# Attention stages of a two-layer decoder: four operations moved within a group's instruction streams

### What does this kernel compute?

```python
x = x + _L0_attn_ref(_layernorm(x), Wqkv, bqkv, Wout, bout)       # rotary positions, biases
x = x + _L1_attn_ref(_layernorm(x), W_query, W_key, W_val, W_out) # plain, no biases
x = x + _L1_xattn_ref(_layernorm(x), ctx, ctx, mask, wq, bq, ...)  # masked, biases
# each of them, per sequence and head:
scores = q @ k.T / sqrt(16)
probs = softmax(scores)
out = concat_heads(probs @ v) @ w_out
```

### What was edited?

Four things are moved; no arithmetic is added or dropped.

- TensorE: of the twelve products of the queries of group G+2, three are made ahead of the maximum scores of sequence 1 and nine behind them (all twelve stood behind).
- TensorE: the shift of sequence 1 stands behind four of the six products of the output of sequence 0, where it stood behind all six.
- VectorE: the low part of the normalised activations of group G+2 is taken between the two masked low query parts, where it stood behind both and behind the reciprocal.
- VectorE: the second turn back of the attention output (`turn_back`, 128x256) stands behind three maxima of sequence 1, where it stood ahead of them. ScalarE's and GpSimd's splitting of that output move back with it.

```diff
-def three_pass(pe, out, w_hi, w_lo, m_hi, m_lo, chunks, begins=True, ends=True):
+def three_pass(pe, out, w_hi, w_lo, m_hi, m_lo, chunks, begins=True, ends=True, products=None):
...
+            if products is not None and 3 * k + n not in products:
+                continue
...
# GpSimd
             def half(G, b, parity):
-                if b == 0 and inside(G - 1):
+                if b == 1 and inside(G - 1):
                     out_low((G - 1) * PAIR + 1, 1)
...
# ScalarE
                 piece(G, 1)
-                if inside(G - 1):
-                    out_high((G - 1) * PAIR + 1, G - 1, 1)
...
                     high_k(G + 1, odd)
+                if inside(G - 1):
+                    out_high((G - 1) * PAIR + 1, G - 1, 1)
                 if inside(G):
                     take_rows(G, 1)
...
# VectorE
+            def low_x(w, par):
+
+                lay, n = at(w)
+                lay.norm.dve_low(dve, n, FA, lay.xT_hi[par], lay.xT_lo[par])
...
                         low_q(G + 1, odd, 0)
                         if not at_first(G, -1):
+                            if normed_here(G + 2):
+                                low_x(G + 2, parity)
                             low_q(G + 1, odd, 1)
                     else:
                         low_k(G + 1, odd)
                         low_q(G + 1, odd, 0)
+                        if normed_here(G + 2):
+                            low_x(G + 2, parity)
                         low_q(G + 1, odd, 1)
...
-                if normed_here(G + 2) and not (x_dram is None and at_first(G, -1)):
-                    lay, n = at(G + 2)
-                    lay.norm.dve_low(dve, n, FA, lay.xT_hi[parity], lay.xT_lo[parity])
+                if normed_here(G + 2) and (not inside(G + 1) or x_dram is not None and at_first(G, -1)):
+                    low_x(G + 2, parity)
...
                     divide((G - 1) * PAIR + 1)
-                    turn_back((G - 1) * PAIR + 1, 1)
...
                 maxima(G, 1)
+                if inside(G - 1):
+                    turn_back((G - 1) * PAIR + 1, 1)
...
# TensorE
-            def queries(w, par):
+            def queries(w, par, part=None):
...
+                x, begun = (lay.xT_hi[par], lay.xT_lo[par]), KC + 1
+                if part != 1:
+                    project(FA, lay.wt, WQ, *x, parts=(0,), products=range(begun))
+                if part != 0:
+                    project(FA, lay.wt, WQ, *x, parts=(0,), products=range(begun, 3 * KC))
+                    project(FA, lay.wt, WQ, *x, parts=(1,)).then_inc(q_full, 1)
...
                     values(G + 1, odd)
+                if inside(G) and inside(G + 2):
+                    queries(G + 2, parity, 0)
                 if inside(G):
                     maximum_scores(G, 1)
                 piece(G, 2)
...
                 if inside(G + 2):
-                    queries(G + 2, parity)
+                    queries(G + 2, parity, 1 if inside(G) else None)
...
                 if inside(G - 1):
-                    output(G - 1, 0)
+                    output(G - 1, 0, range(4))
                 if inside(G):
                     shift_scores(G, 1)
...
                 if inside(G - 1):
+                    output(G - 1, 0, range(4, 3 * KC))
                     output(G - 1, 1)
```

More of the change, by code:

```diff
@@ L1443, in weighted_values, with project @@
                     last.then_inc(av_full, 1)
-            def project(bank, wt, cols, hi, lo, parts=range(KC)):
+            def project(bank, wt, cols, hi, lo, parts=range(KC), products=None):
                 for m in parts:
@@ L1449, in project @@
                     last = three_pass(pe, bank[:, m * TOK:(m + 1) * TOK], lambda k: wt.hi[:, k, wcol],
-                                      lambda k: wt.lo[:, k, wcol], lambda k: hi[:, k, :], lambda k: lo[:, k, :], KC)
+                                      lambda k: wt.lo[:, k, wcol], lambda k: hi[:, k, :], lambda k: lo[:, k, :], KC,
+                                      products=products)
                 return last
@@ L1462, in next_transposes @@
                 next_norm.pe_transpose(pe, 0, FA)
-            def queries(w, par):
+            def queries(w, par, part=None):
                 lay, n = at(w)
-                pe.wait_ge(lay.norm.lo_ok, n + 1)
-                if isinstance(n, int) and n == 0:
+                if part != 1:
+                    pe.wait_ge(lay.norm.lo_ok, n + 1)
+                if part != 1 and isinstance(n, int) and n == 0:
                     lay.wt.wait_split(pe, KC)
-                project(FA, lay.wt, WQ, lay.xT_hi[par], lay.xT_lo[par]).then_inc(q_full, 1)
+                x, begun = (lay.xT_hi[par], lay.xT_lo[par]), KC + 1
+                if part != 1:
+                    project(FA, lay.wt, WQ, *x, parts=(0,), products=range(begun))
+                if part != 0:
+                    project(FA, lay.wt, WQ, *x, parts=(0,), products=range(begun, 3 * KC))
+                    project(FA, lay.wt, WQ, *x, parts=(1,)).then_inc(q_full, 1)
             def keys(w, par, m):
@@ L1507, in value_bias, with output @@
                 last.then_inc(vo_full, 1)
-            def output(G, b):
+            def output(G, b, products=range(3 * KC)):
                 wt = at(G)[0].wt
-                pe.wait_ge(olo_ok, G * PAIR + b + 1)
-                if b == 0:
+                if products[0] == 0:
+                    pe.wait_ge(olo_ok, G * PAIR + b + 1)
+                if b == 0 and products[0] == 0:
                     pe.wait_ge(q_taken, min(G + 4, N) if isinstance(G, int) else G + 4)
@@ L1519, in output @@
                 last = three_pass(pe, FA[:, b * D:(b + 1) * D], lambda k: o_hi[:, b, k, :], lambda k: o_lo[:, b, k, :],
-                                  lambda k: wt.hi[:, k, WO], lambda k: wt.lo[:, k, WO], KC)
+                                  lambda k: wt.hi[:, k, WO], lambda k: wt.lo[:, k, WO], KC, products=products)
                 if b == PAIR - 1:
```

### Where does the old version spend its time?

One profiled execution on the slowest core, in us unless ns is written; L12 is line 12 of the kernel. 1 busy time (PEld: TensorE's weight loads), 2 busy tenths in 40 slices (PEclk: granted clock), 3 DMA queues, 4 the chain that ended last, 5 costly groups with the idle time before them and its releaser, 6 DMA issues. The chain is left out here.

```text
span 1265.4 us, 41371 instructions
## 1 busy us (share of the span) xinstructions
PE 1199.4 (95%) x15386; PEld 1046.9 (83%) x15386; DVE 998.6 (79%) x2464; ACT 823.1 (65%) x1719; POOL 405.9 (32%) x606
## 2 busy tenths in 40 slices
PE   8999999899988999999889999999999998899997
PEld 7888887699878999999777888877777776699997
DVE  6999999656665555565599999989999999588885
ACT  4778787455654554555477878877777785366653
POOL 2333332233212121120212222212222222298884
PEclk9999999899998999999999999999999999999999
DMA  7000000031101000000201000000000000000000
GB/s 257 2 3 0 0 1 3 3 131 33 34 10 34 2 0 0 1 1 1 64 2 69 0 0 1 3 18 20 20 17 25 17 11 3 18 18 25 31 28 34
DMA packets 17189, 29.69 MB, mean 23 GB/s; under 512 B 3792, under 2 KB 8016, under 8 KB 16688
## 3 DMA queue, kind: packets, MB, share of 16 engines
q1 hardware_dynamic: 17072, 28.10, 6.7%
HBM read 23.90 MB, written 4.19 MB: 22 GB/s over the span
## 5 line engine op out<-in xcount | busy, mean ns | idle before, releaser
L1117 DVE TENSOR_REDUCE a_row_max<-a_S 128x4 bf16<-128x512 f32 x384 | 241.1, 679 | 29.5 <-PE a_S L1352 15.3
L833 POOL TENSOR_TENSOR all_odd_split<-a_o_cols,all_odd_split 128x256 fp32r<-128x256 f32 x96 | 71.1, 741 | 437.8 <-ACT all_odd_split L884 437.8
L873 ACT ACTIVATE a_probs<-a_S 128x512 f32<-128x512 f32 x384 | 198.1, 607 | 13.2 <-PE a_S L1427 13.1
L188 POOL TENSOR_TENSOR all_var_eps<-all_moments,all_ln_eps 128x2 f32<-128x2 f32 x96 | 25.5, 266 | 311.5 <-DVE all_moments L183 258.7
L879 ACT ACTIVATE a_max_rows<-a_S 128x128 bf16<-128x128 f32 x96 | 26.6, 277 | 129.0 <-PE a_S L1418 129.0
L1361 PE MATMUL a_S<-a_qm_hi,all_odd_split 32*128 32x256 f32 x1536 | 94.3, 301 | 12.8 <-DVE a_row_max L1117 9.0
L1440 PE MATMUL a_AV<-a_probs,a_v_pad 128*32 128x128 f32 x3072 | 104.3, 276 | 0.8 <-ACT a_v_pad L932 0.4
L1361 PEld LDWEIGHTS a_S<-a_qm_hi,all_odd_split 32*128 32x128 f32 x1536 | 69.4, 183 | 34.6 <-issue 18.6
L106 PE MATMUL c_OUT<-all_odd_split,c_h_hi 128*128 128x256 f32 x512 | 95.1, 284 | 0.9 <-DVE all_x_res L2082 0.9
L1440 PEld LDWEIGHTS a_AV<-a_probs,a_v_pad 128*32 128x32 f32 x3072 | 77.9, 109 | 15.0 <-issue 1.7
L2204 POOL TENSOR_TENSOR d_scaled_hid<-d_hid,all_odd_weights 128x512 f32<-128x512 f32 x64 | 81.4, 1291 | 7.3 <-ACT d_hid L2236 6.4
(11 more groups left out here) (308 smaller groups left out, 3722.0 us busy)
## 6 DMA issues: line engine op xcount, KB each, us to landing
all_cx<-in_ctx_turned SPq DMA_DIRECT2D x32, 256.0 KB, 2.7
out_x<-all_x_res SPq DMA_DIRECT2D x16, 256.0 KB, 2.0
all_x_res<-in_x SPq DMA_DIRECT2D x7, 512.0 KB, 8.4
b_routed_wi<-in_L_ffn_wi_W SPq DMA_DIRECT2D x1, 1024.0 KB, 5.1
b_routed_wo<-in_L_ffn_wo_W SPq DMA_DIRECT2D x1, 1024.0 KB, 7.2
all_even_weights<-in_L_ffn_W_fc SPq DMA_DIRECT2D x1, 1024.0 KB, 4.9
all_even_weights<-in_L_ffn_W_proj SPq DMA_DIRECT2D x1, 1024.0 KB, 6.8
a_a_raw<-in_L_attn_Wqkv SPq DMA_DIRECT2D x3, 256.0 KB, 3.3
```

The costliest lines, as they stand in the source:

```text
L833: pool.tensor_tensor(o_lo[:, b], o_cols[b][:], f32(o_hi[:, b]), ALU.subtract).then_inc(olo_ok, 1)
L873: act.activation(probs[:, b * NQ + j, :], S2[j][:], ACT.Exp, scale=DH ** -0.5).then_inc(exp_ok, 1)
L1117: dve.tensor_reduce(row_max[:, j, 0:QH], S1[j][:].rearrange("p (h k) -> p h k", h=QH), AXX, ALU.max).then_inc(max_ok, 1)
```

### How fast was the old version?

| | |
|---|---|
| time, median of 3 runs | 1271.69 us (1268.02 to 1272.48) |
| profiled execution, its own time | 1267.15 us |
| its span in the profile | 1265.4 us |
| TensorE busy (matmul) | 1199.4 us, 95% |
| VectorE busy | 998.6 us, 79% |
| ScalarE busy | 823.1 us, 65% |
| GpSimd busy | 405.9 us, 32% |
| one group, first attention layer (precise scores of one sequence to those of the next group: 141.31 to 154.90) | 13.59 us |
| one group, second self-attention (736.12 to 749.43) | 13.31 us |
| one group, masked cross-attention (maximum scores to maximum scores: 1000.65 to 1015.86) | 15.21 us |

### Did it help?

Run time stayed within half a per cent, up by 0.49%.

The changed kernel takes 1277.22 us (median of 9 runs, 1275.3 to 1283.14) against 1271.69 us before; the ratio is 1.0049, 95% interval 1.0035 to 1.0063. It is slower by about 5.5 us.

A forecast was written before the change was run, and what follows sets the result against it. It took a chain through TensorE and VectorE, about equally full, to bound the attention groups. Cross-attention +8 us, second self-attention -1.5 and first layer about zero sum to +6 to +7 us: 1278.5 us, range 1264 to 1287.

The forecast's parts named there:

- +8 us forecast for the cross-attention: Cross-attention: maxima start some 0.15 us later, turn back adds 0.45, keys come 0.5 to 0.6 us later in some 15 groups.
- about zero for the first layer: First layer, turning of the maxima: turn back moves VectorE's last maximum back by 0.2 us, the shift gives 0.2 back.
- the forecast had 0.45 and 0.15: Cross-attention, per group: turn back adds 0.45 us behind the maxima; three products ahead start the maxima some 0.15 us later.
- forecast -0.1 us a group and -1.5 us: Second self-attention: sooner shift lets TensorE come earlier where VectorE idles 0.50 us ahead of maxima; VectorE's stream is then full.
- The other side: Cross-attention: if VectorE's stream has hidden slack, filled TensorE waits of about 0.25 us count in some 45 groups; near 1260 us.
- The wait that the products were to fill: Cross-attention, TensorE ahead of the maximum scores: three products take about 0.4 us, about 0.2 of it filling a wait for exponentials.

### Why the prediction came out near the time, and where it was wrong

The forecast of 1278.5 us (1264 to 1287) lies 1.3 us above the measured 1277.22 us, but that nearness is luck in good part: two errors cancelled, +8 us forecast for the cross-attention where the traces show +4.6, and about zero for the first layer where they show +5.9. The main cause of the loss was not in it.

**The main cause: a collision of VectorE and GpSimd.** The change takes GpSimd's splitting of an output block, which used to hold up the bias addition of the residual behind it in GpSimd's queue, to a later place. The bias addition (1.09 us) then runs sooner, beside VectorE's first masked low query part, and that part rises from 0.74 us to between 0.94 and 1.67 in 25 of the 32 groups of the two layers that have such an addition (one of the 25 was held up in the kernel before too). With nothing changed in the new kernel but the bias addition put behind a division, the time fell from 1277.22 to 1270.29 us, level with the kernel before (ratio 0.9992, 0.9977 to 1.0007). With nothing changed in the old kernel but the bias addition put sooner, it rose to 1280.09 us (1272.25 for the old kernel beside it on the same chip). So by medians the collision costs about 7 us, more than the whole measured loss of 5.5 us. Some 3 us of the first of these falls went with a higher granted clock (0.991 against 0.988 at the median): among executions at 0.987 to 0.989 it is 3.8 us (1276.76 to 1272.95). The second cause is the turn back, which now stands behind the maxima: put back with its two splittings, it gives another 1.9 us by medians and 4.0 among the executions at 0.987 to 0.989.

**First attention layer: forecast about zero, measured +5.9 us. This is the step that failed.** It weighed the turn back against the sooner shift on VectorE and TensorE and never looked at what GpSimd's queue would now start, and when. With the bias addition put later this layer takes 211.8 us against 210.7 before; what is left, about 1 us, is near the forecast. Of the 4.7 us that this gives back, 1.4 lie in the last group, where the granted clock of the changed kernel was 0.50 (238.4 to 241.8 us); about 3.3 us are the collision's own. The step's detail held in part. The forecast had the turn back delay the last maximum by 0.2 us and the sooner shift give that back. TensorE's weight load waits 0.4 us longer for that maximum (0.38 to 0.79). In the repeated groups its matmul waits about 0.40 us with the turn back in its old place and 0.59 with it behind the maxima, so the turn back's 0.2 us is right. But the other three moves lengthen that wait too (from about 0.15 to 0.40) and do not shorten the group, which takes 13.67 us with them alone against 13.60 before: nothing was given back.

**Cross-attention: forecast +8 us, 0.5 to 0.6 us in each of some 15 groups; measured +4.6 us.** The size per group was right in the repeated groups of the middle (14.98 to 15.49 us), and so was the place: maxima, turn back, low part of the context, keys. The collision has little part in these groups: with the bias addition put later they stay at 15.45 us, because VectorE only idles longer ahead of the maxima. With the turn back put ahead again as well they fall to 15.12; so the turn back with its splittings costs 0.33 us a group and the other three moves together 0.14, where the forecast had 0.45 and 0.15. The number of groups was wrong: the layer's last three distances between groups, where other work is mixed in, together fell from 49.5 to 48.1 us.

**Second self-attention: forecast -0.1 us a group and -1.5 us, measured -2.7 us.** The mechanism was right (the 0.50 us of idling ahead of the maxima vanish), and the term was too small: a steady group fell from about 13.3 to 13.0 us. Nothing is added to the residual as a bias in this layer, so no collision eats the gain. One distance at the layer's start was over 1 us longer in the profiled execution of the changed kernel (14.0 us) than in the three other kernels that were run (12.7 to 13.0) and in the kernel before (13.0): the granted clock was 0.50 there from 641.2 to 644.6 us. The kernel before lost as much in this layer, from 669.8 to 673.2 us (14.6 us for a distance that takes 13.2 without), so the two nearly cancel in the -2.7 us.

**The other side.** The forecast's way to a faster end, that the filled waits count everywhere, falls for the most part: with the turn back put ahead and the collision away, the three query products, the sooner shift and the sooner low activations together reach 1268.44 us (ratio to the kernel before 0.9974, 0.9960 to 0.9988), not 1260. The wait that the products were to fill was there: the maximum scores of sequence 1, stretched to 0.70 us in a cross-attention group of the kernel before (at 1000.65 us), take 0.51 us in the changed kernel (at 1008.96 us). In the profiled executions the three moves gain in the plain self-attention only (216.3 to 212.6 us, of which some 1.4 are the clock of the kernel before). They lose 0.6 us in the cross-attention and 2.0 in the first layer, where 1.3 lie in the first group at a granted clock of 0.50 (37.5 to 40.9 us) and a repeated group takes 13.67 us against 13.60.

Of the 5.5 us, then, by medians: +6.9 from the collision (1277.22 to 1270.29), +1.9 from the turn back with the two splittings that follow it (1270.29 to 1268.44), and about -3.3 from the other three moves (1268.44 against 1271.69). Among executions at granted clocks of 0.987 to 0.989 the three terms are +3.8, +4.0 and -1.7, together 6.1 (1270.65 to 1276.76). So the signs stand, and the collision and the turn back both cost; which of the two costs more over the whole program is not shown beyond doubt. That the turn back costs something rests also on the distance of the cross-attention's groups.

### What carries over to other kernels?

An instruction that is moved out of an in-order queue also moves all that stood behind it. Before such a move, list what each engine starts next, and what VectorE will be running at that moment: here a bias addition that nobody touched cost more than all that was moved on purpose (3.8 us against 2.3, 1270.65 to 1272.95, among executions at granted clocks of 0.987 to 0.989). And before a difference of a few us is put down to a cause, compare executions at the same granted clock. If a GpSimd operation between two tensors has slack, tie it by a semaphore to a stretch in which VectorE reads from PSUM (here the maxima), and not to the end of another operation in its queue that may move.

### What did the runs show of the hardware?

VectorE's low query part hardly shares the time with GpSimd's bias addition; nearly all of it waits for that to end. In the timeline of the changed kernel:

```profile
1005.90 1.09 POOL L824 TENSOR_TENSOR all_x_res<-all_x_res,all_odd_weights 128x512 f32 x1
...
1006.53 1.00 DVE L1174 SCALAR_TENSOR_TENSOR a_qm_lo<-a_q,all_head_mask,a_qm_hi 128x512 fp32r<-128x512 f32 x1
```

```profile
1037.60 1.67 DVE L1174 SCALAR_TENSOR_TENSOR a_qm_lo<-a_q,all_head_mask,a_qm_hi 128x512 fp32r<-128x512 f32 x1
1037.63 1.09 POOL L824 TENSOR_TENSOR all_x_res<-all_x_res,all_odd_weights 128x512 f32<-128x512 f32 x1
```

The bias addition ends at 1006.99 and the query part at 1007.53; in the second pair they end at 1038.72 and 1039.27; in the first layer, where they began at 153.37 and 153.52 us, at 154.46 and 155.01. Each time VectorE ends 0.54 to 0.55 us behind GpSimd, however long both had run together (0.46, 1.09 and 0.94 us), and it is so in all 25 cases of this trace, with 0.39 to 1.10 us together. An undisturbed query part takes 0.74 us in all, so that some 0.2 us of it passes in spite of the other. The bias addition keeps its 1.09 to 1.10 us throughout.

The Trainium skill says in "SBUF — State Buffer", section "Who interferes with whom", that a VectorE instruction with two inputs in SBUF contends with a GpSimd instruction that reads SBUF, and in its section "Summary: rules for kernel authors" that the second to issue blocks until the first has finished. By that rule the query part, whose queries and their high part both lie in SBUF, is held, and the maxima, which read PSUM, are not; the traces agree, with 0.94 to 1.67 us beside the bias addition for the one, and an unchanged 1.89 us for three of the other. In the second pair VectorE's row begins 0.03 us ahead of GpSimd's and it is VectorE that waits, so a start in the records doesn't tell at that distance which of them came first.
